# Score banks, the place of the value products, and split norm copies in a one-core transformer block

## What was changed

The second half's scores get a bank for each head set (`b_h0`, `b_h1`, `b_w`, `b_y`), and the value sums go back into the score bank of their set. `values_up` comes right behind `query` in both halves, and the second pair of scores right behind the first. The expert products around them, and the orders of ScalarE and VectorE, are moved to match. Each second norm is transposed into two banks of two groups; ScalarE copies one and VectorE the other.

```diff
-        b_sc = [[b_s0, b_s1, b_h0, b_h1], [b_h0, b_h1, b_h0, b_h1]]
-        b_pv = [[b_s0, b_s1, b_h0, b_h1], [b_y, b_y, b_w, b_w]]
+        b_sc = [[b_s0, b_s1, b_h0, b_h1], [b_h0, b_h1, b_w, b_y]]
-        b_n = [[b_t, b_w], [b_o, b_w]]
+        b_n = [b_t, b_w]
+        b_na, b_nb, HN = [b_o, b_w], [b_w, b_y], N // 2
...
# ScalarE, norm_T for the second norms
-                    nc.scalar.activation(h2_h[:, c], b_n[1][c][:], ACT.Identity, scale=cols[:, w:w + 1],
+                    nc.scalar.activation(h2_h[:, c, 0:HN], b_na[c][:, 0:HN], ACT.Identity, scale=cols[:, w:w + 1],
                                          bias=cols[:, b:b + 1]).then_inc(act_hh, 1)
...
+                    nc.scalar.activation(hT[:, 1, 0:HN], b_na[c][:, 0:HN], ACT.Identity, scale=cols[:, w:w + 1],
+                                         bias=cols[:, b:b + 1]).then_inc(act_hT, 1)
...
# ScalarE's order, second half
             gelu(0, 4)
-            gelu(0, 5)
             k_copy(1)
             q_copy(1)
             k_spread(1)
             v_copy(1)
-            for i in range(6, 10):
-                gelu(0, i)
+            gelu(0, 5)
             for r in range(RT):
                 soft_exp(1, r)
             prob_T(1, 0)
             prob_T(1, 1)
-            gelu(0, 10)
-            gelu(0, 11)
+            gelu(0, 6)
+            gelu(0, 7)
             prob_T(1, 2)
             prob_T(1, 3)
-            gelu(0, 12)
-            gelu(0, 13)
+            for i in range(8, 12):
+                gelu(0, i)
             att_T(1)
-            gelu(0, 14)
-            gelu(0, 15)
+            for i in range(12, FB):
+                gelu(0, i)
...
# VectorE
+            def norm_T(c):
+                w, b = cols[:, ROW_LN2W:ROW_LN2W + 1], cols[:, ROW_LN2B:ROW_LN2B + 1]
+                dve.wait_ge(pe_hT, NORMS.index((1, c)) + 1)
+                dve.tensor_scalar(h2_h[:, c, HN:N], b_nb[c][:, 0:HN], w, b, ALU.mult, ALU.add).then_inc(dve_hh, 1)
+                if c:
+                    dve.wait_ge(pe_log, 3)
+                dve.tensor_scalar(hT[:, 1, HN:N], b_nb[c][:, 0:HN], w, b, ALU.mult, ALU.add).then_inc(dve_hT, 1)
...
             accumulate(0, 0)
-            soft_max(1, 0)
-            soft_max(1, 1)
+            for r in range(RT):
+                soft_max(1, r)
             accumulate(0, 1)
-            soft_max(1, 2)
-            soft_max(1, 3)
             accumulate(0, 2)
-            accumulate(0, 3)
             attend(1, 0)
             attend(1, 1)
-            accumulate(0, 4)
+            accumulate(0, 3)
             attend(1, 2)
             attend(1, 3)
+            accumulate(0, 4)
             residual(1)
...
# TensorE, scores: the second pair, and the shifts inside it
-                    pe.wait_ge(dve_dif, 2)
+                    pe.wait_ge(act_v, HALVES)
...
+                for r in shifted:
+                    shift(r)
...
# TensorE's order, first half
             block_gate(1, 4)
+            block_up(1, 4)
             key(0)
             query(0)
-            block_up(1, 4)
+            values_up(0)
             weights_up(1, 1)
             scores(0, 0)
-            values_up(0)
             weights_up(1, 2)
-            shift(0)
+            weights_up(1, 3)
+            scores(0, 1, shifted=(0,))
             shift(1)
-            scores(0, 1)
-            weights_up(1, 3)
             prob_T(0, 0)
+            shift(2)
             prob_T(0, 1)
-            shift(2)
             shift(3)
+            values(0, 0)
             prob_T(0, 2)
-            values(0, 0)
+            values(0, 1)
             prob_T(0, 3)
-            values(0, 1)
             values(0, 2)
...
# TensorE's order, second half
             norm_T(2)
             ffn_up(0, 4)
-            ffn_up(0, 5)
             key(1)
             query(1)
+            values_up(1)
+            ffn_up(0, 5)
+            scores(1, 0)
+            scores(1, 1)
             ffn_down(0, 1)
-            values_up(1)
             ffn_up(0, 6)
             ffn_up(0, 7)
-            scores(1, 0)
             ffn_down(0, 2)
+            prob_T(1, 0)
+            prob_T(1, 1)
+            values(1, 0)
+            prob_T(1, 2)
+            values(1, 1)
+            prob_T(1, 3)
             ffn_up(0, 8)
             ffn_up(0, 9)
-            scores(1, 1)
             ffn_down(0, 3)
+            values(1, 2)
+            values(1, 3)
             ffn_up(0, 10)
             ffn_up(0, 11)
             ffn_down(0, 4)
-            prob_T(1, 0)
-            prob_T(1, 1)
-            values(1, 0)
-            values(1, 1)
-            prob_T(1, 2)
-            prob_T(1, 3)
+            att_T(1)
             ffn_up(0, 12)
-            values(1, 2)
-            values(1, 3)
+            project(1)
             ffn_up(0, 13)
             ffn_down(0, 5)
-            att_T(1)
             ffn_up(0, 14)
-            project(1)
             ffn_up(0, 15)
             ffn_down(0, 6)
             norm_T(3)
```

More of the change, by code:

```diff
@@ L201, in build @@
         act_k, act_hh = sem("act_k"), sem("act_hh")
+        dve_hh, dve_hT = sem("dve_hh"), sem("dve_hT")
         dve_mx, pe_shift, dve_pT = sem("dve_mx"), sem("pe_shift"), sem("dve_pT")
@@ L405, in norm_T @@
                 if slot == 1:
-                    nc.scalar.activation(h2_h[:, c], b_n[1][c][:], ACT.Identity, scale=cols[:, w:w + 1],
+                    nc.scalar.activation(h2_h[:, c, 0:HN], b_na[c][:, 0:HN], ACT.Identity, scale=cols[:, w:w + 1],
                                          bias=cols[:, b:b + 1]).then_inc(act_hh, 1)
-                if c and slot == 0:
+                    if c:
+                        act.wait_ge(dve_hl, 1)
+                        act.wait_ge(pe_log, 3)
+                    nc.scalar.activation(hT[:, 1, 0:HN], b_na[c][:, 0:HN], ACT.Identity, scale=cols[:, w:w + 1],
+                                         bias=cols[:, b:b + 1]).then_inc(act_hT, 1)
+                    return
+                if c:
                     act.wait_ge(pe_v, 1)
[L410 to L413, removed]
+                nc.scalar.activation(hT[:, 0], b_n[c][:], ACT.Identity, scale=cols[:, w:w + 1],
                                      bias=cols[:, b:b + 1]).then_inc(act_hT, 1)
@@ L704, in k_copy @@
                 ins.then_inc(dve_kx, 1)
+            def norm_T(c):
+                w, b = cols[:, ROW_LN2W:ROW_LN2W + 1], cols[:, ROW_LN2B:ROW_LN2B + 1]
+                dve.wait_ge(pe_hT, NORMS.index((1, c)) + 1)
+                dve.tensor_scalar(h2_h[:, c, HN:N], b_nb[c][:, 0:HN], w, b, ALU.mult, ALU.add).then_inc(dve_hh, 1)
+                if c:
+                    dve.wait_ge(pe_log, 3)
+                dve.tensor_scalar(hT[:, 1, HN:N], b_nb[c][:, 0:HN], w, b, ALU.mult, ALU.add).then_inc(dve_hT, 1)
             def norm_split(c):
                 dve.wait_ge(act_hT, NORMS.index((1, c)) + 1)
+                dve.wait_ge(dve_hT, c + 1)
                 dve.tensor_tensor(h2_l[:, c], hT[:, 1], h2_h[:, c].bitcast(F32), ALU.subtract).then_inc(dve_hl, 1)
@@ L729, in attend @@
             def attend(c, r):
-                at = 0 if c == 0 else (r % 2) * GROUPS * VW
-                dve.wait_ge(pe_pv, RT * c + (r + 1 if c == 0 else r // 2 * 2 + 2))
+                dve.wait_ge(pe_pv, RT * c + r + 1)
                 if c:
                     dve.wait_ge(pe_aT, c)
-                o = b_pv[c][r][:, at:at + GROUPS * VW].rearrange("p (g v) -> p g v", v=VW)
+                o = b_sc[c][r][:, 0:GROUPS * VW].rearrange("p (g v) -> p g v", v=VW)
                 link(dve.reciprocal(rsum[:, r], o[:, :, HG * HD:VW]))
@@ L818, in _ @@
             mids(1, 2)
+            mids(1, 3)
             row_max(2)
@@ L822, in _ @@
             prob_T(1)
[L823 to L827, removed]
+            for r in range(RT):
+                attend(0, r)
             residual(0)
@@ L832, in _ @@
             norm_stats(2)
+            norm_T(0)
             norm_split(0)
@@ L857, in _ @@
             accumulate(0, 5)
+            norm_T(1)
             norm_split(1)
@@ L982, in norm_T @@
                 for g in range(GROUPS):
-                    ins = pe.transpose(b_n[slot][c][:, g * P:(g + 1) * P], hn[:, slot, g], ident[:])
+                    if slot == 0:
+                        dst = b_n[c][:, g * P:(g + 1) * P]
+                    else:
+                        dst = (b_na, b_nb)[g // 2][c][:, g % 2 * P:(g % 2 + 1) * P]
+                    ins = pe.transpose(dst, hn[:, slot, g], ident[:])
                 ins.then_inc(pe_hT, 1)
@@ L1003, in values_up, with scores @@
                 ins.then_inc(pe_v, 1)
-            def scores(c, pair):
+            def scores(c, pair, shifted=()):
                 banks = b_sc[c][2 * pair:2 * pair + 2]
@@ L1044, in prob_T @@
                 pe.wait_ge(act_exp, RT * c + r + 1)
-                if c:
-                    pe.wait_ge(*((dve_dif, 3 + r) if r < 2 else (act_pT, r + 1)))
                 for g in range(GROUPS):
@@ L1058, in values @@
                         q = g * GB + b
```

(4 more changed lines are left out.)

## What the kernel has to compute

```python
y   = cond_moe(x)                              # 8 experts of width 64, top 2, and a shared one
hn  = layernorm(y, ln1_w, ln1_b)
q, k, v = split(hn @ in_proj_w.T + in_proj_b)  # 16 heads of 8
s   = where(causal, q @ k.T / sqrt(8), -inf)   # within each sequence, 32 x 32
x1  = y + (softmax(s) @ v) @ out_proj_w.T + out_proj_b
hn2 = layernorm(x1, ln2_w, ln2_b)
g   = top2(softmax(hn2 @ router_w.T))          # gates
out = x + x1 + sum_e g[e] * (gelu(hn2 @ w1[e]) @ w2[e])   # 8 experts, 256 hidden
```

## Baseline

| what | before |
|---|---|
| median of 3 runs (range) | 139.48 us (139.04 to 141.49) |
| profiled execution: time / span | 139.12 / 137.1 us |
| mean granted clock of TensorE | 0.982 |
| busy: TensorE, VectorE, ScalarE, GpSimd | 120.4, 75.2, 61.4, 35.7 us |
| chain that ended last, TensorE's / VectorE's / ScalarE's share | 61% / 14% / 6% |
| an up projection in that chain | three pieces of 0.23 us |
| the ScalarE copies `h2_h` (L406) and `hT` (L413) at 57.7 us | 0.78 and 0.77 us |
| a table load of ScalarE at 86.7 us | 1.28 us |

### Its profile

How to read it: one execution, slowest core, us unless ns; L and a number is a source line. 1 busy time by engine, 2 the same in 40 slices (tenths; PEclk the granted TensorE clock), 3 DMA queues, 4 the chain that set the end, 5 groups by cost and what they waited for, 6 DMA issues and landing times.

```text
span 137.1 us, 3534 instructions
## 1 busy us (share of the span) xinstructions
PE 120.4 (88%) x1428; PEld 100.0 (73%) x1428; DVE 75.2 (55%) x297; ACT 61.4 (45%) x108; POOL 35.7 (26%) x38
## 2 busy tenths in 40 slices
PE   5899999999859889599999998799669999999940
PEld 4588789875547679288697887588559897999930
DVE  3449489785736637747173785530854708333450
ACT  0763432676713632546843471953160633333300
POOL 6700000011309950309909400000030590000000
PEclk9999999999999999999999999999986999999997
DMA  3959850000000000000000000000000030000002
GB/s 100 224 146 255 262 167 7 0 0 2 0 5 5 5 5 0 0 0 2 0 5 5 0 5 0 0 5 0 0 5 0 0 77 2 5 0 0 0 18 59
DMA packets 7677, 4.69 MB, mean 34 GB/s; under 512 B 2519, under 2 KB 7150, under 8 KB 7662
## 3 DMA queue, kind: packets, MB, share of 16 engines
q1 hardware_dynamic: 7030, 4.20, 11.4%
q10 hardware_dynamic: 632, 0.28, 0.7%
HBM read 3.95 MB, written 0.52 MB: 33 GB/s over the span
## 4 chain that ended last, share of the span: by engine, by line
PE 61%; DVE 14%; issue 10%; ACT 6%; POOLq 4%; POOL 1%; DVEq 0%; ACTq 0%
PE b_o L1125 7%; PE b_t L1125 5%; POOLq L68 4%; PE b_y L951 4%; PE b_s L873 3%; PE b_s L877 3%; PE b_s L874 3%; PE b_h L873 3%; PE b_h L874 3%; PE b_h L877 3%; DVE x_tok L759 2%; PE b_h L1029 2%; PE b_y L1145 2%; PE b_h L1048 1%; PE b_s L890 1%
## 5 line engine op out<-in xcount | busy, mean ns | idle before, releaser
L463 ACT ACTIVATE p<-b_s 128x512 f32<-128x512 f32 x22 | 13.0, 600 | 14.3 <-PE b_s L877 11.9
L1125 PEld LDWEIGHTS b_o<-w_s,p 128*128 128x128 f32 x128 | 15.3, 192 | 2.2 <-DVE x_tok L759 1.6
L1125 PE MATMUL b_o<-w_s,p 128*128 128x128 f32 x128 | 15.9, 277 | 0.7 <-DVE x_tok L759 0.7
L1125 PEld LDWEIGHTS b_t<-w_s,p 128*128 128x128 f32 x116 | 15.4, 208 | 1.2 <-issue 0.7
L1125 PE MATMUL b_t<-w_s,p 128*128 128x128 f32 x116 | 16.0, 295 | 0.0
L298 POOL TENSOR_TENSOR expo<-euler,rt 128x32 f32<-128x32 f32 x2 | 10.9, 5449 | 9.7 <-DVE rt L601 9.7
L328 POOL TENSOR_TENSOR w_l<-w_s,w_h 128x512 fp32r<-128x512 f32 x4 | 5.1, 1294 | 28.2 <-DVE hn L693 23.7
L315 POOL TENSOR_TENSOR vx<-vc,vmask 128x512 f32<-128x512 f32 x8 | 9.9, 1278 | 7.5 <-ACT vc L438 7.5
L759 DVE SCALAR_TENSOR_TENSOR x_tok<-b_o,gates,x_tok 128x128 f32<-128x128 f32 x32 | 9.0, 344 | 5.2 <-PE b_o L1125 5.0
L463 ACT ACTIVATE p<-b_h 128x512 f32<-128x512 f32 x10 | 5.9, 598 | 10.7 <-PE b_h L877 6.1
L323 POOL TENSOR_TENSOR x_tok<-x_tok 128x512 f32<-128x512 f32 x2 | 2.5, 1273 | 30.4 <-DVE hn L693 30.4
(11 more groups left out here) (265 smaller groups left out, 259.3 us busy)
## 6 DMA issues: line engine op xcount, KB each, us to landing
w_s<-in_L_ffn_w SPq DMA_DIRECT2D x1, 1024.0 KB, 7.1
x_tok<-in_x SPq DMA_DIRECT2D x6, 64.0 KB, 2.9
out<-x_tok SPq DMA_DIRECT2D x6, 64.0 KB
wgate<-in_L_cond_w_gate SPq DMA_DIRECT2D x1, 256.0 KB, 3.4
wup<-in_L_cond_w_up SPq DMA_DIRECT2D x1, 256.0 KB, 4.0
wdown<-in_L_cond_w_down SPq DMA_DIRECT2D x1, 256.0 KB, 3.9
proj<-in_L_ffn_in_proj_w SPq DMA_DIRECT2D x1, 192.0 KB, 2.3
x_tok<-in_x ACTq DMA_DIRECT2D x2, 64.0 KB, 2.3
```

The source lines that it names most:

```text
L463: nc.scalar.activation(p[:, k % RING], b_h[c][i][:], ACT.Gelu).then_inc(act_gel, 1)
L1125: return pe.matmul(dst, p[:, (FB * c + i) % RING, g * P:(g + 1) * P], w2_s[:, i], start=first, stop=(u == 1), skip_group_check=True)
```

## A guess before measuring

TensorE was taken to bound the kernel, its idle time and lost clock being what can be won. 2.5 + 1.7 + 0.8 + 1.0 + 0.2 - 1.5 = 4.7 us, so 139.5 becomes 134.8 us, between 131.5 and 138.0.

## On the chip

Run time went down by 4.8%.

| what | before | after |
|---|---|---|
| median (range) | 139.26 us (138.00 to 141.49), 4 runs | 132.32 us (131.96 to 137.12), 4 runs |
| ratio of the times, 95% interval | | 0.952 (0.944 to 0.961) |
| profiled execution: time / span | 139.12 / 137.1 us | 132.35 / 130.3 us |
| mean granted clock | 0.982 | 0.994 |
| busy: TensorE, VectorE, ScalarE, GpSimd | 120.4, 75.2, 61.4, 35.7 us | 118.4, 77.6, 60.6, 35.8 us |

A forecast was written before the change was run, and what follows sets the result against it.

The forecast's parts named there:

- The hole ahead of the second half's second norm: TensorE's wait for `hn` before `norm_T(3)`: more expert products behind `project(1)` should close it, winning 2.5 us.
- The clock behind it: In the 5 us after 101 us the granted clock was 0.66; it should hold with the hole gone, worth 1.7 us.
- Waits inside the second half's attention: Four separate score banks should remove the softmax waits and part of the 0.8 us idle from 84 to 90 us: 0.8 us.
- new waits: ScalarE runs four exponentials, two copies and a table load before the expert activations that free the up banks: 1.5 us lost.
- the first half: Value products leave the stretch between scores and shifts; their 1.7 us stall may only move, so 1.0 us for earlier softmax.
- The split copies of the norms: Halved copies of the norms should release the first up projection perhaps 0.2 us sooner, the rest hidden behind other matmuls.

## Afterwards

### Why the prediction held, and what it missed in the first half

The change made the kernel faster by 6.9 us, 139.3 to 132.3 us; a gain of 4.7 us, to 134.8 us, was forecast, and the range held the result. The main cause is idle time of TensorE that was filled with work that it had to do anyway, in two places, and the clock that comes with it: in the profiled executions its idle time fell from 16.7 to 11.9 us, and its busy time for the same 1428 matmuls from 120.4 to 118.4 us.

- **The hole ahead of the second half's second norm.** It was said that the expert products now behind the projection would cover the 4.5 us from residual to normalised rows, and win 2.5 us. They did: the wait of 2.5 us is gone, while the way itself still takes 4.5 us. With only the projection put back among the expert products as before, the wait is 2.5 us again, that stretch 2.57 us longer, and the kernel took 136.3 us.
- **The clock behind it.** 1.7 us were forecast, from a granted clock of 0.66 for 5 us. Ten useless matmuls put into the hole of the old kernel kept the clock at 1.00, and shortened the stretch behind it from 7.07 to 5.45 us: 1.6 us. The Trainium skill, page "TensorE: Matmul & The Clock Gate", section "HAM oscillation — how this bites in real kernels", tells of a kernel whose matmuls start at the low clock again behind each wait for a DMA; the trace agrees, for a wait for other engines, with a down block of 3.24 us behind the hole and 1.71 us without it. Not every execution shows the loss: with the projection put back, one of four had a mean clock of 0.979 and three had 0.992 to 0.995, against 0.994 after the change. What decides it is not shown.
- **Waits inside the second half's attention.** The forecast took 0.8 us off for the separate score banks and added 1.5 us of new waits. Between the second half's two norms TensorE was idle 3.88 us before, of which 1.36 us lie outside the hole, and 1.60 us after: the old waits were replaced by others of nearly the same sum. The net loss was 0.2 us, where 0.7 us were forecast; the two terms were not told apart. That the banks are what allows the earlier projection was argued and not tried.
- **The step that was too small: the first half.** It was counted at 1.0 us, since the 1.7 us stall "may only move". It moved into the scores and shrank to 0.47 us, and the wait of 0.6 us for the spread keys went as well; the stretch became 2.54 us shorter. The miss is the size of this term: 1.5 us of the 2.2 us that the forecast was short. It was not seen that the stall lasts as long as a 16 KB block of TensorE's program is on its way, less the time for which the instructions ahead of that block keep TensorE busy: TensorE goes on 2.4 us behind the block's packet both before and after, and at the same matmul of its program, the 345th, which is a value product before and a score after. With the value products alone put back behind the scores, the stall is 2.0 us, the wait for the keys 1.2 us, and all 2.54 us are lost. With eight useless matmuls put in front of them there, at most 0.2 us of the stall is left and the stretch stays the same to 0.04 us.
- **The split copies of the norms.** 0.2 us were forecast. With the second norms back in one bank the kernel takes 132.64 us, and only 0.14 us is found in the trace.

The stretches add up: 2.54 (first half) + 0.13 (split) + 2.22 (hole, less 0.2 us of new waits) + 1.92 (clock 1.62, and 0.3 us which the split does not explain: against the old kernel with its hole filled, the down block starts 0.2 us sooner behind the transposes of the norm, as it no longer waits for VectorE to empty its bank, and takes 1.71 in place of 1.81 us) = 6.8 us, the difference of the spans.

### What to carry to other kernels

Where one engine bounds the kernel, look for its longest idle piece and ask what stands behind the start of the chain that it waits for: starting that chain some 3 us earlier among the same instructions won the hole here and, in the profiled executions, the clock. Filling the hole with useless matmuls first shows cheaply how much of the loss is clock. A wait without a named releaser, in a run of very short instructions, may be the program's own arrival; a sign is that it stays at the same count of instructions when their order changes. Put long matmuls, or a wait that is needed anyway, ahead of it.

### What the runs showed of the hardware that was not expected

- **TensorE waits for its own program.** In seven traces TensorE went on 2.3 to 2.5 us behind a 16 KB packet on the instruction queue (37.75 to 40.20 us before, 35.60 to 38.04 us after), with stalls of 0.47 to 2.0 us, whether it was in the value products or in the scores. In all seven, in three orders of the first half, 344 matmuls of TensorE stand ahead of the stall. That the packet is TensorE's is inferred from this and from the run in which useless work hid the stall. The Trainium skill, page "Runtime: NRT & Kernel Launch", section "Instruction fetch mechanics", says that each engine's program is fetched in blocks of 16 KiB by a queue of its own, and calls the cost mostly hidden. The packets agree with the block's size; where 118 value products run in 1.2 us, the cost is not hidden.
- **The clock after a short stall is not the same each time.** Behind stalls of 1.6 us (first half) and 0.92 us (second half) the granted clock fell to 0.50, the level of 1.2 GHz, in two traces, and stayed at 1.00 behind 1.6, 1.7 and 2.0 us (first half) in three others.
- **Half the width is not half the time.** ScalarE's copy of 128x512 into `h2_h` took 0.78 us, and that of 128x256 took 0.56 us (VectorE's other half 0.54 us), so that splitting one copy between two engines won 0.22 us of it.
